# A graph layer's edge sums kept in the PSUM banks of the matmul

## What was changed

The sum of the products and the gathered rows is written back to `ps_z` in place of SBUF. ScalarE's first exp reads it there, VectorE writes the softplus over its second half, and the message reads that half. The products of a quad now wait for the message of the quad two before it (`msg_ready`), where they waited for its sum (`z_ready`). Three waits that guarded the SBUF buffers go.

```diff
--- before.py
+++ after.py
@@ -587,7 +587,7 @@
                         pe.wait_ge(edge_in[u % ES], loads(l, turn, u))
                         pe.wait_ge(win_in[u % ES], loads(l, turn, u, GQ))
                         if live(turn, u, -2):
-                            pe.wait_ge(z_ready, m - 1)
+                            pe.wait_ge(msg_ready, m - 1)
                         for k in range(TQ):
                             mm = nc.tensor.matmul(ps_z[u % 2][:, k, :], left[:, u % ES, k * P:(k + 1) * P],
                                                   right[:, u % ES, k // TG, :], start=True, stop=True)
@@ -712,7 +712,7 @@
                     act.wait_ge(z_ready, m + 1)
                     if live(turn, u, -2):
                         act.wait_ge(soft_ready, m - 1)
-                    nc.scalar.activation(lnz[:, h], z[:, h], ACT.Exp).then_inc(exp_ready, 1)
+                    nc.scalar.activation(lnz[:, h], ps_z[h][:], ACT.Exp).then_inc(exp_ready, 1)
                     act.wait_ge(exp_ready, m + 1)
                     nc.scalar.activation(lnz[:, h], lnz[:, h], ACT.Ln, bias=1.0).then_inc(ln_ready, 1)
 
@@ -899,9 +899,7 @@
                         m = turn * SL + u + l * QUADS
                         dve.wait_ge(z_mm, m + 1)
                         dve.wait_ge(gath_in[u], gathered(l, turn, u))
-                        if live(turn, u, -2):
-                            dve.wait_ge(soft_ready, m - 1)
-                        nc.vector.tensor_tensor(z[:, h], ps_z[h][:], gath[:, u], ALU.add).then_inc(z_ready, 1)
+                        nc.vector.tensor_tensor(ps_z[h][:], ps_z[h][:], gath[:, u], ALU.add).then_inc(z_ready, 1)
 
                     if live(turn, u, -2):
                         rows = [first_row(dve, (turn * SL + u - 2) * GQ + g) for g in range(GQ)]
@@ -910,9 +908,8 @@
                         h = (u - 1) % 2
                         m = turn * SL + u - 1 + l * QUADS
                         dve.wait_ge(ln_ready, m + 1)
-                        if live(turn, u, -3):
-                            dve.wait_ge(msg_ready, m - 1)
-                        nc.vector.scalar_tensor_tensor(soft[:, h], lnz[:, h, :, F:Z], CAP, z[:, h, :, F:Z],
+                        there = ps_z[h][:, :, F:Z]
+                        nc.vector.scalar_tensor_tensor(there, lnz[:, h, :, F:Z], CAP, there,
                                                        ALU.min, ALU.max).then_inc(soft_ready, 1)
 
                     if live(turn, u, -1):
@@ -922,7 +919,7 @@
                         dve.wait_ge(soft_ready, m + 1)
                         if live(turn, u, -3):
                             dve.wait_ge(sums_mm, m - 1)
-                        nc.vector.tensor_tensor(msg[:, h], gate[:, h], soft[:, h],
+                        nc.vector.tensor_tensor(msg[:, h], gate[:, h], ps_z[h][:, :, F:Z],
                                                 ALU.mult).then_inc(msg_ready, 1)
 
                     for g in range(GQ):
```

## What the kernel has to compute

```python
def _cgconv(x, src, dst, edge_attr, Wf, bf, Ws, bs, gamma, beta, rmean, rvar):
    z = concatenate([x[dst], x[src], edge_attr], axis=-1)            # 50000 x (128+128+64)
    msg = sigmoid(z @ Wf + bf) * softplus(z @ Ws + bs)               # 50000 x 128
    summed = segment_sum(msg, dst, num_segments=n)
    cnt = segment_sum(ones, dst, num_segments=n)
    out = summed / maximum(cnt, 1.0)[:, None]
    out = (out - rmean) * rsqrt(rvar + BN_EPS) * gamma + beta
    return out + x

h = maximum(layernorm(x), 0.0)
out = x + _cgconv(_cgconv(h, ..layer 1..), ..layer 2..)
```

## Baseline

| what | value |
|---|---|
| time, median of 3 runs (range) | 1125.21 us (1124.72 to 1129.7) |
| span of the profiled execution | 1116.8 us |
| busy: PE, DVE, ACT, POOL | 847.0, 826.7, 575.7, 800.6 us |
| chain that ended last | POOL 56%, issue 29%, DVE 3%, DMA 2% |
| TensorE clock granted, 100 to 300 us / 800 to 1080 us | 0.89 / 0.82 of full speed |

### One profiled run, no edit

The page is one execution under the profiler, slowest core; times in us unless marked ns, Lnnn a source line. Parts: engine busy times, 40 slices in busy tenths (PEclk is TensorE's granted clock), DMA queues, the critical chain, the costliest instruction groups (busy, mean ns, idle before and its releaser), DMA issues.

```text
span 1116.8 us, 21573 instructions
## 1 busy us (share of the span) xinstructions
PE 847.0 (76%) x3955; PEld 654.1 (59%) x3955; DVE 826.7 (74%) x1781; ACT 575.7 (52%) x680; POOL 800.6 (72%) x864
## 2 busy tenths in 40 slices
PE   3998778777787877787697767787777777777775
PEld 2666556565565655565576556566656555556554
DVE  8768777777777777777698777776777777776775
ACT  3466555555555555555404555554455554554451
POOL 3377777777777777777427777777777777777771
PEclk9999988888889889888798888867888888887887
DMA  4866666666666566665367666656565656556652
GB/s 138 282 185 197 180 180 181 180 178 183 176 179 181 175 180 180 180 182 177 101 222 212 190 173 176 176 177 177 175 176 174 180 170 183 172 175 174 178 152 76
DMA packets 120948, 197.76 MB, mean 177 GB/s; under 512 B 25889, under 2 KB 70486, under 8 KB 120918
## 3 DMA queue, kind: packets, MB, share of 16 engines
q0 software_dynamic: 37536, 102.55, 32.8%
q1 hardware_dynamic: 68182, 69.98, 20.2%
q10 hardware_dynamic: 15200, 24.92, 7.2%
HBM read 182.63 MB, written 14.71 MB: 177 GB/s over the span
## 4 chain that ended last, share of the span: by engine, by line
POOL 56%; issue 29%; DVE 3%; DMA 2%; POOLq 1%; PE 1%; DVEq 0%
POOL work L467 54%; DMA work<-b_table,idx 2%; POOL idx L449 1%; DVE node L887 1%; DVE work L904 1%; DMA b_table<-node 0%; DVE x_rows L840 0%; DVE work L876 0%; PE ps_s L606 0%; PE ps_s L539 0%; DVEq L311 0%; POOLq L280 0%; DVE work L915 0%; DVE acc L939 0%; POOLq L448 0%
## 5 line engine op out<-in xcount | busy, mean ns | idle before, releaser
L467 POOL DMA_INDIRECT work<-b_table,idx x782 | 772.5, 988 | 229.6 <-issue 215.1
L592 PE MATMUL ps_z<-right,left 128*128 128x256 f32 x1568 | 503.1, 477 | 15.3 <-issue 8.3
L715 ACT ACTIVATE work<-work 128x1024 f32<-128x1024 f32 x196 | 207.1, 1057 | 472.2 <-DVE work L904 467.0
L606 PE MATMUL ps_s<-hot,msg 128*128 128x64 f32 x1568 | 244.8, 300 | 225.5 <-DVE msg L925 124.2
L592 PEld LDWEIGHTS ps_z<-right,left 128*128 128x128 f32 x1568 | 356.3, 238 | 92.9 <-issue 22.4
L606 PEld LDWEIGHTS ps_s<-hot,msg 128*128 128x128 f32 x1568 | 219.4, 208 | 309.7 <-DVE acc L939 138.2
L904 DVE TENSOR_TENSOR work<-ps_z,work 128x1024 f32<-128x1024 f32 x196 | 239.8, 1223 | 192.8 <-issue 120.7
L717 ACT ACTIVATE work<-work 128x1024 f32<-128x1024 f32 x196 | 207.2, 1057 | 6.2
L915 DVE SCALAR_TENSOR_TENSOR work<-work 128x512 f32<-128x512 f32 x196 | 135.8, 693 | 57.1 <-issue 54.9
L925 DVE TENSOR_TENSOR msg<-work 128x512 f32<-128x512 f32 x196 | 136.0, 694 | 17.8
L951 DVE TENSOR_SCALAR left<-dst_b,target 64x256 f32<-64x256 int32 x392 | 135.2, 346 | 0.0
(11 more groups left out here) (94 smaller groups left out, 255.5 us busy)
## 6 DMA issues: line engine op xcount, KB each, us to landing
left<-in_edge_t SPq DMA_DIRECT2D x196, 128.0 KB
right<-a_table SPq DMA_DIRECT2D x392, 64.0 KB
dst_b<-in_dst_row ACTq DMA_DIRECT2D x190, 128.0 KB
work<-b_table,idx POOLq DMA_INDIRECT x782
b_table<-work SPq DMA_DIRECT2D x4, 640.0 KB, 3.3
a_table<-work SPq DMA_DIRECT2D x4, 640.0 KB, 4.1
b_table<-node SPq DMA_DIRECT2D x4, 640.0 KB, 3.4
a_table<-node SPq DMA_DIRECT2D x4, 640.0 KB, 4.2
```

The source lines that it names most:

```text
L467: nc.gpsimd.indirect_dma_start(gath[:, u, k, :], None, b_table, bass.IndirectOffsetOnAxis(ap=idx[:, u // ES, u % ES * TQ + k:u % ES * TQ + ...
L592: mm = nc.tensor.matmul(ps_z[u % 2][:, k, :], left[:, u % ES, k * P:(k + 1) * P], right[:, u % ES, k // TG, :], start=True, stop=True)
L606: mm = nc.tensor.matmul(sums[:, g, 0, :], msg[:, v % 2, g * TG + k, :], hot[:, v, g * TG + k, :], start=k == 0, stop=k == TG - 1)
L715: nc.scalar.activation(lnz[:, h], z[:, h], ACT.Exp).then_inc(exp_ready, 1)
```

## Expected

GpSimd's gathers set 5.05 us a quad; a new VectorE-TensorE loop would take 5.82 us in the mean. The 0.77 us more over 196 quads gives 151 us, 1276 us in all, leaned to 1290 us; range 1205 to 1400 us.

## Timing with the edit

The edit cost 19.9% of the run time.

The changed kernel takes 1351.32 us (median of 4 runs, 1345.67 to 1356.78) against 1125.34 us beside it: 1.1993 times the time before, 95% interval 1.1944 to 1.2041. It is slower by a fifth.

A forecast was written before the change was run, and what follows sets the result against it.

The forecast's parts named there:

- the six gather slots: GpSimd's gathers in the edge loops: their slots can't hide the longer turn, 5.82 us against 5.05 us, recurring every quad.
- The turn outside the products: Edge loops: sum to end of message 2.97 us, 0.14 us until TensorE starts, some 0.14 us back.
- the term that was mis-sized: TensorE's products in the turn: 2.57 us a quad in the mean, 1.99 at full clock, 3.73 at the lower.
- the shorter way back: Handover from the end of the products to VectorE's next sum: some 0.14 us, an estimate from the other handover.
- a further fall as a margin: TensorE's clock: idling before the products, already below full in both layers, so a lean from 1276 to 1290 us.
- the clock full throughout: TensorE's products at 1.99 us, a turn of 5.24 us: about 1163 us for the whole kernel.
- The way back: VectorE's PSUM operations shorter, clock full, loop within the gathers' 5.05 us: 1125 us; chances faster 0.02, within half a per cent 0.04.
- The lead of the products before: Edge loops of the old kernel: a quad's products are ready almost a whole step before the sum needing them.

## Looking back

### Why the prediction was right, and where its size was off

The forecast was slower, 1290 us, within 1205 to 1400 us; the kernel took 1351.32 us.

- **The main cause.** In the changed kernel the products may start only after the message of the quad two before, and the next sum waits for the products. That closes a loop through VectorE and TensorE which comes back in every quad, so the six gather slots don't hide it (no run had a third tile `ps_z`). With this wait put alone into the old kernel, its sums and softplus left in SBUF, the time was 1387.09 us. With the softplus of the changed kernel written to SBUF, so that the products wait for it and no longer for the message, it was 1118.89 us. The forecast had this right: the chain of waits left the gathers for the products, softplus and message.
- **The turn outside the products.** It was summed to 2.97 us from the sum to the end of the message, 0.14 us to TensorE and some 0.14 us back. A turn of the trace after has 2.96, 0.14 and 0.04 us. Right to a tenth of a microsecond, though within it register loads, and not the sum, end last (last section).
- **The products: the term that was mis-sized.** The forecast took 2.57 us, their mean before, which gave 1276 us, and leaned 14 us upward for the clock. They measured 622.2 us over 196 quads, 3.17 us. The 0.60 us missing, 196 times, are 118 us, so with this term the sum comes to about 1394 us; the shorter way back, 0.04 for 0.14 us, takes about 20 us off again. Of the remaining 23 us some 12 lie between the profiled executions, whose spans differ by 238.1 us, and the medians, which differ by 226.0 us; the other 11 are not traced to a term.
- **The size of the clock's part.** The forecast took the clock as it had been and a further fall as a margin. With extra products, which serve for nothing else, in TensorE's idle stretch, the granted clock stood at 1.00 and 0.96 in the two layers, the products took 2.09 us a quad, and the changed kernel took 1143.04 us: of 226 us, 208 went with the clock, and about 18 remained. Not all of this is a fall of the clock. Of the 213.5 us that the products lost, the old kernel spent 94 too (503.1 against 408.7 us), off the path; 119 us (622.2 against 503.1 us) came with the new wait. The same extra products in the old kernel changed nothing (1125.87 us). So nearly all of the loss takes both: the loop puts the products on the path, and a clock below full makes them long. The forecast had put the kernel with the clock full throughout at about 1163 us, which was 20 us too much.
- **The way back.** It asked for operations on PSUM that run shorter on VectorE and for a full clock, and named 1125 us. The first did not come: the sum took 1233 ns against 1223, the softplus 696 against 693, the message 689 against 694. A nearly full clock, brought about by the extra products, gave 1143.04 us.
- **The lead of the products before.** The forecast said that they were ready almost a whole step before their sum. That was too much: products of 1.99 us ended 4.1 us before it in a step of 5.3 us, and products of 3.73 us, which ended at 905.10 us, 0.74 us before the sum at 905.84 us. It changed nothing, as the sums of the old kernel waited for them only 18.3 us in all.

On the clock, the rows show that TensorE stood idle for 368.2 us over 196 sets of products in the changed kernel, 1.88 us ahead of each, that its mean clock fell to 0.81 in one stretch of the first layer and 0.71 in one of the second, and that with the extra products, which left 246.8 us of that idle time, it rose. The Trainium skill, "TensorE: Matmul & The Clock Gate", Part 1 ("What's actually happening"), describes two levels of the clock, the lower one the default state, from which activity releases the engine; the granted clock of single sets of products here, 1.00 with 1.97 us and 0.52 with 3.64 us, agrees with two levels. Whether the idle block itself or the smaller share of work decides was not separated: the extra products change both. The mean over a span is also not the clock during the products: with the wait alone it was 0.787 against 0.768 in the changed kernel, although the products took 637.3 against 622.2 us.

On the operands, the Trainium skill, "VectorE: DVE Perf Modes", under "Specifications", puts VectorE closer to SBUF and ScalarE closer to PSUM. The trace agrees in direction for ScalarE, whose exp fell from 1057 to 1024 ns with its operand in PSUM; on VectorE the largest rise was 10 ns.

### What to carry to other kernels

A buffer held until its last reader is done ties the producer to that reader: before keeping a result in PSUM, add up the turn that the reuse wait closes, and compare it with the stage's pace. Write the TensorE term of that turn at both clock levels, since the wait which puts the products on the path also leaves TensorE idle ahead of them, and here what the clock lacked to full made 208 of 226 us. One operation fewer in the turn, the message of 0.69 us, brought the time back to that of the gathers.

### What the runs showed of the hardware that was not expected

Adding 195.0 us of TensorE work that nobody reads made a kernel 208 us faster: the granted clock rose, and the 213.5 us by which the kernel's own products became shorter account for all of it.

VectorE's queue works on register loads while its vector operation runs, and in the changed kernel these loads, not the sum, end last. The chain of waits of the changed kernel, 500 to 520 us (start us, us, what):

```profile
511.13 0.07 DVE ps_z L902
511.24 0.31 DVEq L311
...
511.58 0.19 DVEq L311
...
511.96 0.30 DVEq L311
...
512.29 0.19 DVEq L311
...
512.58 0.71 DVE ps_z L912
```

The sum begins at 511.13 and lasts 1.23 us, to 512.36; the loads of the two window rows (L311) end at 512.48, and the softplus follows at 512.58. They hold 14% of the whole chain, the sum 2%. By this chain a shorter sum would not have shortened the loop here; no run tried that, or the loads at another place.
